# Starting the third table of a graph network with writes cut into 1160-byte packets

**Profiler page.** The page is one execution under the profiler, slowest core; times in us unless marked ns, Lnnn a source line. Parts: engine busy times, 40 slices in busy tenths (PEclk is TensorE's granted clock), DMA queues, the critical chain, the costliest instruction groups (busy, mean ns, idle before and its releaser), DMA issues. The chain is left out here.

```text
span 2847.8 us, 40999 instructions
## 1 busy us (share of the span) xinstructions
PE 1823.9 (64%) x14520; PEld 1268.9 (45%) x14520; DVE 1589.1 (56%) x3208; ACT 1358.0 (48%) x2634; POOL 2109.7 (74%) x1582
## 2 busy tenths in 40 slices
PE   5778888886654544552686777787577666777400
PEld 2445444443322222321575665666455555565300
DVE  3221011113756655665786787778556666666499
ACT  4544444445544444543464555555444444444243
POOL 6788888877778777876788888887788888788500
PEclk9999999999655555555565566556555555555555
DMA  8645454545766665665699998999865555555499
GB/s 284 163 93 105 97 114 87 117 84 137 226 173 177 197 167 158 195 195 121 119 124 95 123 104 108 115 122 105 146 164 145 147 148 147 146 147 150 100 396 372
DMA packets 384293, 434.99 MB, mean 153 GB/s; under 512 B 266730, under 2 KB 293162, under 8 KB 383578
## 3 DMA queue, kind: packets, MB, share of 16 engines
q1 hardware_dynamic: 86874, 271.57, 28.5%
q0 software_dynamic: 137984, 49.47, 23.6%
q10 hardware_dynamic: 159232, 111.32, 16.9%
HBM read 224.78 MB, written 228.40 MB: 159 GB/s over the span
## 5 line engine op out<-in xcount | busy, mean ns | idle before, releaser
L1053 PE MATMUL ps<-key_bits 17*128 17x512 bf16 (+3 forms) x784 | 339.3, 502 | 230.3 <-ACT key_bits L866 117.1
L877 ACT ACTIVATE same<-ps,less 128x512 bf16<-128x512 f32 (+1 forms) x686 | 424.4, 650 | 118.1 <-PE ps L1053 97.6
L785 POOL DMA_INDIRECT sums<-to_add,src_to x196 | 326.9, 1668 | 97.7 <-issue 82.0
L785 POOL DMA_INDIRECT sums<-to_add,dst_to x196 | 328.7, 1677 | 75.8 <-issue 62.8
L785 POOL DMA_INDIRECT table<-to_add,src_to x196 | 324.7, 1657 | 75.5 <-issue 55.6
L785 POOL DMA_INDIRECT table<-to_add,dst_to x196 | 321.4, 1640 | 71.0 <-issue 60.8
L1012 PE MATMUL ps<-parts,same 128*128 128x49 bf16 (+1 forms) x5880 | 264.9, 215 | 152.0 <-ACT parts L916 108.8
L1012 PEld LDWEIGHTS ps<-parts,same 128*128 128x128 bf16 x5880 | 255.8, 118 | 176.0 <-ACT parts L916 111.6
L1089 PE MATMUL ps<-wide,turned 96*128 96x96 f32 x1176 | 257.0, 401 | 77.3 <-ACT turned L851 60.7
L1089 PEld LDWEIGHTS ps<-wide,turned 96*128 96x128 f32 x1176 | 240.0, 307 | 102.8 <-ACT turned L851 80.0
L760 POOL DMA_INDIRECT rows<-table,src_i x196 | 204.3, 1043 | 64.2 <-issue 55.2
(11 more groups left out here) (165 smaller groups left out, 3541.0 us busy)
## 6 DMA issues: line engine op xcount, KB each, us to landing
table<-bulk_rows SPq DMA_DIRECT2D x56, 1015.0 KB
bulk_rows<-table SPq DMA_DIRECT2D x56, 1015.0 KB
table<-nodes ACTq DMA_DIRECT2D x8, 2548.0 KB
bulk_rows<-table SPq DMA_DIRECT2D x56, 364.0 KB
sums<-bulk_rows SPq DMA_DIRECT2D x56, 343.0 KB
bulk_rows<-sums SPq DMA_DIRECT2D x56, 343.0 KB
table<-bout ACTq DMA_DIRECT2D x56, 343.0 KB
sums<-bulk_rows SPq DMA_DIRECT2D x56, 336.0 KB
```

The source lines that it names most:

```text
L785: pool.indirect_dma_start(out=to, out_offset=bass.IndirectOffsetOnAxis(ap=key[:, t:t + 1], axis=0), in_=to_add[:, gg % STAGED, k * width:( ...
L877: act.activation(same[:, gg % SAME, first:first + n], filled[:, 0:n], ACT.Relu, bias=less_16[:, :]).then_inc(s_emptied, 1)
L1053: last = pe.matmul(to[:, at:at + n], lhsT=key_bits[:, gg % 2, j * P:(j + 1) * P], rhs=key_bits[:, gg % 2, 0:n], start=True, stop=True)
```

**Old kernel.**

- Median of 3 runs: 2838.44 us (2838.02 to 2841.71)
- The profiled execution, its own time: 2849.62 us
- Its span in the profile: 2847.8 us
- Busy in the span: POOL 74%, PE 64%, DVE 56%, ACT 48%
- DMA: 434.99 MB in 384,293 packets, mean 153 GB/s

**Task.**

```python
# L0: src -> dst
out = segment_sum(x[src] * edge_weight[:, None], dst)
# L1: dst -> src
gate = silu(edge_attr @ W1.T + b1) @ W2.T + b2 + adapt_logit   # adapt_logit from the types of both ends
msg = gate * h[dst] * (cw * node_mult[dst])[:, None]
agg = segment_sum(msg, src) / clip(segment_sum(node_mult[dst], src), 1e-8)
x1 = layernorm(h + agg) * gamma + beta
# L2: dst -> src
agg = segment_sum(edge_weight[:, None] * x[dst], src) @ weight + bias
# L3: src -> dst, with a loop at each node
out = segment_sum((x @ W)[src] * (dinv[src] * dinv[dst])[:, None], dst) + b

x = layernorm(x + L0(x));  x = layernorm(x + L1(x))
x = layernorm(x + L2(x));  x = layernorm(x + L3(x))
```

**Patch.** For the third table alone, a write is described as 7 pieces per partition in place of one. Each piece is two rows (2 x 145 values of 4 bytes, 1160 bytes), and all seven are read from the same first two rows of the source, with a stride of 0. The bytes written, the places they go to, the number of DMA instructions and the semaphore counts are as before. The other tables are started as before.

```diff
                 to, of, width = ((sums1_c, zeros, W), (table2_c, begin2, W3), (sums3_c, bias3_c, D))[layer - 1]
-                sync.dma_start(to[:, at, :], of[:, 0:C * width].rearrange("p (c w) -> p c w", w=width)).then_inc(s_zero[layer], 16)
+                if layer == 2:
+                    two = of[:, 0:2 * width].rearrange("p (a n) -> p a n", a=1).to_broadcast([P, HALF, 2 * width])
+                    sync.dma_start(to[:, at, :].rearrange("p (a k) w -> p a (k w)", k=2), two).then_inc(s_zero[layer], 16)
+                else:
+                    sync.dma_start(to[:, at, :], of[:, 0:C * width].rearrange("p (c w) -> p c w", w=width)).then_inc(s_zero[layer], 16)
```

**Effect.** The edit cost 1.4% of the run time.

| | before | after |
|---|---|---|
| Median | 2840.07 us | 2880.47 us (2879.14 to 2880.95) |
| Ratio | 1 | 1.0142, 95% interval 1.0124 to 1.0159 |
| Span of the profiled execution | 2847.8 us | 2877.4 us |
| DMA packets | 384,293 | 427,302 |
| GpSimd busy | 2109.7 us | 2115.2 us |

The kernel became 40 us slower. 43,009 packets were added, as 56 writes of 896 packets in place of 128 should; the bytes are the same.

What follows compares the result with a forecast made beforehand. The prediction took GpSimd's adds to bound the second round, the only one changed. Five to eight groups gaining about 1 us each, 5 to 8 us in all, gave 2833 us as likeliest, range 2819 to 2844 us.

Steps and rivals of the forecast that it cites:

- What bounds the round: Second round: GpSimd sets the pace with 196 adds of 1.59 us; 95.5 us idle before adds, some 37 us of it waits.
- the adds' own landing: Second round: most of the wait before adds is their own landing, since gaps of 2.5 to 3.5 us remain without writes.
- Their time on 16 engines stays about that of the large ones: Third table's writes: 43,000 more packets, an estimated 50 ns per 1160-byte piece against 0.38 us per 8120 bytes, cost about equal time.
- a straight line through the mean packets of two queues: Packet prices from SyncE's queue, 164 ns at 3664 bytes, and ScalarE's, 87 ns at 2063 bytes; 8120 bytes take 0.38 us.
- Small packets would let the adds through earlier: Second round: adds land up to 3 us later behind large packets, under 1 us behind small; gain 5 to 8 us.
- The strongest case for the other side: Seven times the descriptors hold engines longer, 4.5 us a write instead of 3; kernel takes 2850 us; chance of slower 0.13.

**Why the prediction was wrong: the cost of a piece beside other transfers.**

**The main cause.** The changed kernel took 2880.47 us in place of 2840.07 us because a burst of two writes made of 1160-byte pieces occupied the DMA engines for 13.1 us in place of 8.8 us. The bursts then outlasted the 7.3 us in which GpSimd issues a group's four adds and the 4 to 5 us of gathers behind them. Where GpSimd waited, the adds' data landed some 4 to 8 us after their issue (the last three groups aside), their completion signal came 1.2 us behind the data in place of 0.5 us, and the next group's adds started 0.8 to 0.9 us after it. So 25 groups waited in place of 13, for 70 us in place of 38. With large packets and half as many bytes more, a burst of 12.7 us, the kernel lost the same: ratio 1.0144 beside the change's 1.0142. With the writes spaced so that many went out alone, small pieces stood at ratio 1.0083 and large ones at 0.9954. Spacing gained each some 17 us in the round, and most of the difference between them was left, since 13 and 10 groups still met more than one write; where about one write was in flight, 3 of 20 groups waited with small pieces, 4.4 us in all, and none of 17 with large ones.

**What bounds the round: right.** The prediction had GpSimd setting the pace of the second round and some 37 us of its idle time as waits for landings. Counted group by group it was 38 us. The other rounds stayed within 0.6 us. The prediction then took most of that wait for the adds' own landing, because gaps of 2.5 to 3.5 us also stand at the end of the round, where no write is left. That was wrong: those three gaps make up under 8 of the 38 us, and all ten other groups that waited had 2 to 3.6 writes in flight.

**"Their time on 16 engines stays about that of the large ones": the step that failed.** The prediction, which put the kernel at 2833 us (2819 to 2844 us) with a chance of 0.13 for slower, took 50 ns for a piece of 1160 bytes and 380 ns for one of 8120. The second was read off a straight line through the mean packets of two queues, which gives 44 ns at 1160 bytes. By these numbers a write would keep a DMA engine busy for 2.8 us in place of 3.0 us. Over the 56 writes the medians were 52 and 307 ns, but the sum runs over means and in company: 71.5 and 330 ns, so 4.0 us a write per engine in place of 2.6 us. In the two runs with spaced writes, a write that went alone and met nothing else lasted 3.4 to 3.5 us in place of 2.7 to 2.8 us, and one that met a load, with 1.4 to 1.8 us per engine of its packets in its time, lasted 5.8 to 6.6 us in place of 4.0 to 4.3 us. Writes and loads leave SyncE together in this kernel, so the price that counts is the second. The means that the line went through are mixtures: 164 ns at 3664 bytes says little of how 1160 bytes behave beside a load.

**Small packets would let the adds through earlier: it did not happen.** The prediction had an add land up to 3 us late behind large packets and under 1 us behind small pieces, and put the gain at 5 to 8 us in all. Where one write was in flight, adds landed 2.2 us after issue beside small pieces and 1.8 us beside large ones, in the two runs with spaced writes. The most that is to be seen of finer turns is that in the groups that waited the data landed 6.1 us after the issue, against 7.0 us beside a burst as long of large packets; the later signals took that back (7.3 and 7.6 us to the completion).

**The strongest case for the other side was the right mechanism, too small.** The prediction priced 80 ns a piece, 4.5 us a write and 2850 us for the kernel. The piece cost 71.5 ns, less than that, and the loss was 40 us instead of 12. What it missed is how many groups stood just short of waiting. Before the change, in 9 of 13 groups with about two writes in flight the adds landed just in time: their landing was hidden under gathers, without any reserve beyond a few microseconds. All 20 such groups waited after it. The landings got later by a few microseconds where the slack was nearly used up, so one change of price made many groups wait at once.

**What the trace alone would have misled about.** Reading the same SBUF rows seven times was not the cost: with seven different source places the ratio was 1.0162. Nor was the queue: moved to ScalarE's queue, large writes took 2852.83 us beside 2851.65 us. The Trainium skill, "DMA: Bandwidth & Descriptors", section "Issuing engines are not separate DMA queues", says that DMAs from either engine end on the same 16 DMA engines and that only issue time is saved; these two times agree.

**What stays open.** Why a small piece costs more beside a load was not separated: the traces show that its mean time rises (60 ns in the writes that met nothing, 71.5 ns in the changed kernel), not what in the DMA engines makes it rise. Nor do they show why the completion signals come later behind small pieces in a burst; that part is 0.7 of the 1.9 us by which completions came later in groups with 1.4 MB or more in flight, and no run changed it alone. About 10 of the 40 us stand in no pair of traces. A run with every write truly alone was not made.

**What to carry to other kernels.**

Before cutting a background transfer into smaller pieces, compare the duration of the whole burst that it goes out in, not of one packet, with the time that hides it; here a critical chain waited for its own small DMAs to land behind that burst. Slack that looks free in the list of waits may be nearly used up: look at how late the landings already are in the groups that do not wait. If background writes are in the way, space them with their large packets kept, which gave 0.9954 of the time here.

**What the runs showed of the hardware.**

- DMA pieces of 1160 bytes in DRAM writes were far from free: 3.4 to 3.5 us alone for 1.04 MB, against 2.7 to 2.8 us in pieces of 8120 bytes, and 5.8 to 6.6 against 4.0 to 4.3 us beside a load. The Trainium skill, "DMA: Bandwidth & Descriptors", section "Specifications", gives 512 bytes or more as the transfer size for line rate. The packets here are over twice that and the write was still a quarter slower alone, so for this case the measurement decides.
- Splitting by position costs the same whether the source repeats (2880.47 us, 1.0142) or not (2894.91 us, 1.0162, on a chip where the kernel before took 2851.65 us).
- GpSimd went on 0.81 to 0.88 us after the last rise of the semaphore it waited for, in all waits of the second round before the change and in all but one after it. The rise came 0.5 us after the last data of the adds behind bursts of large pieces and 1.2 us after it in the changed kernel.
